# Bf16 products of zeros ahead of the TensorE stages of two phases, in a three-phase kernel on eight cores

## The chip, the cores and the metric

The kernel runs on one Trainium2 chip, on all 8 NeuronCores at once (two dies of four). Each core takes two of the sixteen sequences; the cores don't exchange anything. The time is device microseconds of the slowest core. Before the change it is 973.1 us, the median of three runs (966.48 to 975.96).

## The reference

The input is x, 16 sequences x 1024 tokens x 256 features, f32. Four layers follow each other, each with a residual and a layer norm behind it:

```
x = layernorm(x + L0_attn(x))   # performer attention (16 heads of 16) and a GELU MLP 256-1024-256
x = layernorm(x + L0_ffn(x))    # x and weight rounded to a 6-bit grid in blocks of 32, then x @ w.T + bias
x = layernorm(x + L1_attn(x))   # delta rule, 4 heads of 64, in chunks; two causal filters; a gate; Wo
x = layernorm(x + L1_ffn(x))    # GELU MLP 256-2048-256, weighted by the sum of two expert weights
```

L1_attn makes q, k, v by projection, a four-tap causal convolution and silu, normalises q and k per head, and for each block of tokens solves a unit lower triangular system of 32 x 32 blocks: `inv = (I + tril(beta k k^T, -1))^-1`. A state S of 64 x 64 per head is carried along the sequence: `u = inv (beta v) - inv (beta k) S`, `o = q S + tril(q k^T) u`, `S = S + k^T u`. Beside this v runs through two causal filters, of 5 and of 64 taps for each of the 256 channels. A gate, a small MLP on x and on statistics of the four candidates, mixes short filter, long filter, delta output and v. The expert weights of the last layer cover the first 1024 tokens, which is the first sequence; every core works the layer out for its first sequence, and core 0's is the one returned.

## The kernel before

The program has three phases, each a block of five engine programs with a barrier behind it. They share the eight PSUM banks (one bank is 128 partitions x 512 f32).

`phase_a` (up to about 434 us on the slowest core) does the first two layers and q, k, v of the third, in eight steps of 256 tokens. The change does not touch it.

`phase_bi` (434 to 576 us) is the middle phase. It does two jobs side by side. One goes over 16 steps of 128 tokens: load q, k and xb, turn xb (`turn_x`, job xT), beta, a GpSimd power that gives the scale of the keys, scaled keys `kn` on VectorE, turn them (`turn_k`, job kT), the gram matrices of 32 x 32 blocks (`gram`), masked into `i_below` and stored. Eight steps at a time the blocks are gathered from memory into `i_A`, 128 small systems side by side in the partitions, and VectorE inverts them in a chain of small products (`invert`, lines 1313 to 1322). The other job is the two filters: the taps are turned (`turn_taps`), VectorE splits them into bf16 parts (`take_taps`), `make_matrix` builds from them banded matrices by bf16 products with a shifted unit matrix (16 stages of 16 products), and `apply_filters` multiplies windows of v by them (16 stages of 16 f32 products, which the profile shows as 32). Windows are loaded and filtered rows stored by SyncE's queue, which also carries all loads and stores of the first job, in one order.

`phase_cd` (576 us to the end) is the last phase, 16 steps of 128 tokens, two lanes (the two sequences) in turn. In a step TensorE turns keys and queries (`turn_qk`, lines 2220 and 2221), makes the grams (`gram`, 2230), multiplies keys and state (`k_state`, stage kS, 2244), then goes four times through `solve` (2254, 32 x 32 blocks) and three times through `carry` (2268) in alternation: ScalarE copies each solved block to `c_u` (1862), VectorE subtracts each carried block from `c_z` (2019). Then follow `o_of` (stage o, 2278 and 2282) and `new_state` (dS, 2291), which the next step of the same lane needs. For two steps together come the gate (turn_x, base, statsT, pre, logits), then turned output and projection (oT, Wo), and from step 3 on, a group of two tiles at a time, the expert layer (moe_up 2347, moe_down 2364), whose products are 128 x 128 x 256 columns.

The order of all stages on every engine is one list, sorted by due times that are worked out from shares written in the code (`BI_SHARES`, `CD_SHARES`); each engine runs the stages that it has, in that order. A stage of TensorE opens a bank and then issues:

```
def open_bank(s, job, *read):
    b = plan.bank(s, job)
    for j in read:
        in_sbuf(pe, s, j)
    pe.wait_ge(bank_read[b], plan.free(s, job))
    return psum[b]
```

It waits until the inputs named in `read` have been copied to SBUF and until the bank's last content has been read. In some stages another wait stands behind it: turn_x of the middle phase waits for its load, both turnings of keys for the scaled keys, the first make_matrix for the split taps. A step's load in the middle phase waits, from step 8 on, for the scaled keys of eight steps before.

Of the kernel before, what the change touches and what calls it, by code (L numbers as in the profile page):

```python
# [14 lines left out]
P = 128  # L15
# [139 lines left out]


def constants(nc, ctx):

    def sb(name, shape):
# [5 lines left out]
        "neg_half": sb("neg_half", [P, 16]),  # L165
        "half": sb("half", [P, 16]),
    }
    wrote = ctx.enter_context(nc.semaphore("constants_written"))
    with nc.Block() as block:
        @block.gpsimd  # L170
        def _(pool):
            pool.memset(k["ident"][:], 0.0)
            pool.memset(k["keep_causal"][:], 1.0)
# [780 lines left out]


def phase_bi(nc, w, k, scratch, batches, banks):

# [74 lines left out]
    with ExitStack() as ctx:  # L1032
# [328 lines left out]
        def _(pe):  # L1361
            ident = k["ident"]

            def open_bank(s, job, *read):
# [11 lines left out]
            def turn_x(s):  # L1376

                if s == 0:
                    pe.wait_ge(landed, 16 * (1 + 2 * K2))
                dst = open_bank(s, "xT")  # L1380
                pe.wait_ge(x_in[s % LOADS], 48 * (uses(s, LOADS) + 1))
                for c in range(C):
                    ins = pe.transpose(dst[:, c * P:(c + 1) * P], x_b[s][:, c * P:(c + 1) * P], ident[:])
                fill(ins, s, "xT")
# [8 lines left out]
            def turn_k(s):  # L1393

                dst = open_bank(s, "kT")
                pe.wait_ge(S["kn_ready"], seq(s))
                for r in range(PAIRS):
                    ins = pe.transpose(dst[:, r * P:(r + 1) * P], kn[s][:, r * P:(r + 1) * P], ident[:])
                fill(ins, s, "kT")

            def gram(s):

                dst = [open_bank(s, "G0", "kT"), open_bank(s, "G1")]
                for r in range(PAIRS):
                    for b in range(BLOCKS):
# [7 lines left out]
            def turn_taps(s):  # L1413

                pe.wait_ge(landed, 16 * (1 + 2 * K2))
                dst = open_bank(s, "taps")
                for n in range(K2):
                    for c in range(C):
                        ins = pe.transpose(dst[:, (n * C + c) * P:(n * C + c + 1) * P],
                                           taps[:, c, n].rearrange("p t k -> p (t k)"), ident[:])  # L1420
                fill(ins, s, "taps")

            def make_matrix(s):

                g, m = s // MADE, 2 * (s % MADE)
                dst = [open_bank(s, "made0"), open_bank(s, "made1")]
                if s == 0:
                    pe.wait_ge(parts_made, 1)
# [9 lines left out]
            def apply_filters(s):  # L1438
# [4 lines left out]
                if q == 0:  # L1443
# [3 lines left out]
                    pe.wait_ge(window_in[g % 2], 16 * window_dmas * (g // 2 + 1))  # L1447
                dst = open_bank(s, "out")
                for n in range(CH_PER_BANK):
                    for side in range(SIDES):  # L1450
# [21 lines left out]
               "turn_logits", "softmax")  # L1472
CD_MOE_LATE, CD_MOE_UP, CD_MOE_DOWN = 0.699, 2.212, 2.051


def phase_cd(nc, w, k, scratch, out, out_moe, batches, banks):
# [80 lines left out]
    with ExitStack() as ctx:  # L1557
# [629 lines left out]
        def _(pe):  # L2187
            ident = k["ident"]

            def open_bank(s, job, *read):  # L2190
# [11 lines left out]
            def turn_x(s):  # L2202

                dst = open_bank(s, "xT")
                for lane in range(LANES):
                    r = s - s % LANES + lane
# [6 lines left out]
            def turn_qk(s):  # L2213

                sl = s % SLOTS
                dst = open_bank(s, "qkT")
                pe.wait_ge(N["kn_ready"], seq(s))
                for r in range(PAIRS):
# [5 lines left out]
            def gram(s):  # L2224

                dst = [open_bank(s, "G0", "qkT"), open_bank(s, "G1")]
                for r in range(PAIRS):
                    for o in range(2):
# [6 lines left out]
            def k_state(s):  # L2235
# [4 lines left out]
                if tile_of[s]:  # L2240
                    in_sbuf(pe, step_of[lane_of[s], tile_of[s] - 1], "dS")
                dst = open_bank(s, "kS", "qkT")
                for r in range(PAIRS):
                    ins = pe.matmul(dst[:, r * P:(r + 1) * P], qkT[s % SLOTS][:, r, 0], state[:, lane_of[s], r],  # L2244
# [3 lines left out]
            def solve(b):  # L2248

                def stage(s):  # L2250
                    sl, rows = s % SLOTS, slice(b * CUT, (b + 1) * CUT)
                    dst = open_bank(s, f"solve{b}", f"carry{b}" if b else "kS")
                    for h in range(H):
                        ins = pe.matmul(dst[rows, h * DH:(h + 1) * DH], inverse[sl][rows, h], z[sl][rows, h],  # L2254
# [4 lines left out]
            def carry(b):  # L2259

                def stage(s):
                    sl, rows = s % SLOTS, slice(b * CUT, (b + 1) * CUT)
                    known = slice(0, b * CUT if b < 3 else P)
                    if b == 1:
                        in_sbuf(pe, s, "G1")
                    dst = open_bank(s, f"carry{b}", f"solve{b - 1}")
                    for h in range(H):
                        ins = pe.matmul(dst[rows, h * DH:(h + 1) * DH], grams[sl][known, h % 2, h // 2, 0, rows],  # L2268
# [4 lines left out]
            def o_of(s):  # L2273

                sl = s % SLOTS
                dst = open_bank(s, "o", f"solve{BLOCKS - 1}")
                for r in range(PAIRS):
                    pe.matmul(dst[:, r * P:(r + 1) * P], qkT[sl][:, r, 1], state[:, lane_of[s], r],  # L2278
# [7 lines left out]
            def new_state(s):  # L2286

                sl = s % SLOTS
                dst = open_bank(s, "dS")
                for r in range(PAIRS):  # L2290
                    ins = pe.matmul(dst[:, r * P:(r + 1) * P], kn[sl][:, r * P:(r + 1) * P],  # L2291
# [189 lines left out]
```

## Time and profile before

| | |
|---|---|
| median of three runs | 973.1 us |
| the profiled execution | 974.67 us |
| its span (slowest core, 3) | 972.7 us |
| spans of the eight cores | 946.9 to 972.7 us |
| TensorE busy | 802.8 us, 83% |
| VectorE busy | 581.9 us, 60% |
| ScalarE busy | 390.9 us, 40% |
| GpSimd busy | 274.9 us, 28% |
| moved by DMA | 57.71 MB |

The span runs from the first to the last instruction of the slowest core; some 2 us of the execution's time lie around it. Busy time of TensorE is the union of its products' times, whose ends are modelled. The granted clock (PEclk) is the share of full speed, 2.4 GHz, that TensorE was given; its low level, 0.50, is 1.2 GHz. An f32 product of the program shows as two records, a turning as one.

### The profile page before, as it was taken

What the parts mean: (1) busy time and instruction counts of PE and PEld (TensorE: products, weight loads), DVE (VectorE), ACT (ScalarE), POOL (GpSimd) and SP (SyncE); (2) the same over time, 40 slices, a digit from 0 to 9 for tenths busy, and PEclk for the clock granted to TensorE, in tenths of its full rate; (3) what the DMA queues carried; (4) which work ended last, traced back from release to release, by engine and by line L of the source; (5) the groups of instructions that cost most, each with busy time, mean ns of one, the idle gap of its engine ahead of it and who ended that gap; (6) DMA issues with size and microseconds to landing.
All of it is one profiled execution on the core that took longest, in us unless ns stands there. A gap on an engine that the chain in (4) does not pass through costs nothing. (4 is left out here: it accounts for less than half of the span.)

```text
span 972.7 us, 16777 instructions; the slowest of 8 cores (946.9 to 972.7 us)
## 1 busy us (share of the span) xinstructions
PE 802.8 (83%) x6088; PEld 664.6 (68%) x6088; DVE 581.9 (60%) x1801; ACT 390.9 (40%) x863; POOL 274.9 (28%) x490
## 2 busy tenths in 40 slices
PE   3697999999999988455988308989899999998876
PEld 2576887878787867345877306777677787776765
DVE  0477488676767575543336753658877687776420
ACT  1242353626262624334553101153455446536541
POOL 2022231212121212102752010215444353454430
PEclk9799999888888889667565655566789999998998
DMA  6100001010101010028986787620303113000000
GB/s 171 57 1 1 23 12 44 12 44 12 44 11 33 12 34 11 33 75 192 178 156 107 115 132 195 183 55 2 82 3 81 50 44 84 12 1 23 11 22 11
DMA packets 127585, 57.71 MB, mean 59 GB/s; under 512 B 88784, under 2 KB 126480, under 8 KB 127248
## 3 DMA queue, kind: packets, MB, share of 16 engines
q1 hardware_dynamic: 127504, 56.63, 25.3%
q8 instruction: 50, 0.82, 0.3%
q14 instruction: 31, 0.25, 0.1%
HBM read 38.69 MB, written 17.92 MB: 58 GB/s over the span
## 5 line engine op out<-in xcount | busy, mean ns | idle before, releaser
L409 POOL TENSOR_TENSOR a_shift<-a_mean_var,a_eps 128x2 f32<-128x2 f32 x32 | 6.5, 204 | 310.9 <-DVE a_mean_var L673 310.9
L690 DVE SCALAR_TENSOR_TENSOR a_cv<-a_raw,a_taps,a_cv 128x256 f32<-128x256 f32 x144 | 68.1, 546 | 8.2 <-ACT a_cv L556 7.3
L1781 POOL TENSOR_TENSOR c_stats<-c_l2sq,half 128x16 f32<-128x16 f32 x16 | 46.7, 2921 | 74.4 <-DVE c_l2sq L2055 74.4
L2347 PE MATMUL c_bank<-c_moe_xT,c_moe_w 128*128 128x256 f32 x256 | 63.4, 400 | 1.1 <-ACT c_moe_xT L1937 1.1
L770 PE MATMUL a_bank<-a_w,a_hidden 128*128 128x256 f32 x256 | 61.9, 404 | 1.6 <-ACT a_hidden L538 1.6
L883 PE MATMUL a_bank<-a_turned,a_w 128*128 128x256 f32 x256 | 61.4, 402 | 1.3 <-ACT a_turned L494 1.3
L2364 PE MATMUL c_bank<-c_moe_w,c_moe_hidden 128*128 128x256 f32 x256 | 59.8, 385 | 0.0
L770 PEld LDWEIGHTS a_bank<-a_w,a_hidden 128*128 128x128 f32 x256 | 51.0, 202 | 12.1 <-ACT a_hidden L538 4.7
L883 PEld LDWEIGHTS a_bank<-a_turned,a_w 128*128 128x128 f32 x256 | 51.1, 202 | 9.3 <-ACT a_turned L494 1.8
L1862 ACT ACTIVATE c_u<-c_bank 32x256 f32<-32x256 f32 x64 | 24.0, 375 | 82.0 <-PE c_bank L2254 81.3
L2347 PEld LDWEIGHTS c_bank<-c_moe_xT,c_moe_w 128*128 128x128 f32 x256 | 49.6, 200 | 9.1 <-ACT c_moe_xT L1937 1.3
L2364 PEld LDWEIGHTS c_bank<-c_moe_w,c_moe_hidden 128*128 128x128 f32 x256 | 47.2, 190 | 7.2 <-issue 0.3
L1197 POOL TENSOR_TENSOR i_coef<-i_base,i_exponent 128x12 f32<-128x12 f32 x16 | 37.0, 2312 | 39.1 <-ACT i_base L1269 23.7
L2254 PE MATMUL c_bank<-c_z,c_inverse 32*32 32x64 f32 x512 | 41.7, 238 | 4.4 <-DVE c_z L2019 3.3
L650 DVE TENSOR_TENSOR a_masked<-a_bank,keep_causal 128x512 f32<-128x512 f32 x64 | 39.4, 678 | 9.2 <-PE a_bank L835 8.9
L2220 PE MATMUL c_bank<-ident,c_kn 128*128 128x128 f32 x32 | 11.5, 372 | 39.9 <-POOL c_kn L1788 39.9
L503 ACT ACTIVATE a_turned<-a_bank 128x512 f32<-128x512 f32 x24 | 14.4, 599 | 70.0 <-PE a_bank L751 67.3
L2254 PEld LDWEIGHTS c_bank<-c_z,c_inverse 32*32 32x32 f32 x512 | 32.5, 118 | 14.6 <-issue 5.8
L2268 PE MATMUL c_bank<-c_u,c_grams 32*32 32x64 f32 (+2 forms) x384 | 35.6, 244 | 7.7 <-ACT c_u L1862 4.6
L2019 DVE TENSOR_TENSOR c_z<-c_z,c_bank 32x256 f32<-32x256 f32 x48 | 20.2, 420 | 35.5 <-PE c_bank L2268 34.6
L2268 PEld LDWEIGHTS c_bank<-c_u,c_grams 32*32 32x32 f32 (+2 forms) x384 | 27.1, 122 | 19.2 <-issue 12.4
L2220 PEld LDWEIGHTS c_bank<-ident,c_kn 128*128 128x128 f32 x32 | 5.5, 173 | 44.3 <-issue 44.0
(303 smaller groups left out, 1990.0 us busy)
## 6 DMA issues: line engine op xcount, KB each, us to landing
c_moe_w<-in_moe_w SPq DMA_DIRECT2D x2, 2048.0 KB, 14.6
a_x<-in_x SPq DMA_DIRECT2D x8, 256.0 KB, 4.2
a_w<-in_w SPq DMA_DIRECT2D x2, 1024.0 KB, 9.8
scratch_xb<-a_xb SPq DMA_DIRECT2D x8, 256.0 KB, 2.4
scratch_q<-a_qkv_rows SPq DMA_DIRECT2D x8, 256.0 KB, 2.8
scratch_k<-a_qkv_rows SPq DMA_DIRECT2D x8, 256.0 KB, 3.2
scratch_v<-a_qkv_rows SPq DMA_DIRECT2D x8, 256.0 KB, 3.2
i_qk<-scratch_q SPq DMA_DIRECT2D x16, 128.0 KB, 4.4
```

The source lines that it names most:

```text
L650: ins = dve.tensor_tensor(masked[t][:, r], src[:].rearrange("p (h i) -> p h i", h=C * 2), k["keep_causal"][:, None, :].broadcast_to([P, C ...
L690: ins = dve.scalar_tensor_tensor(cv[s][:, n, c], raw[s][:, n, c, j:j + TOK], taps[:, n, c, j:j + 1], cv[s][:, n, c], ALU.mult, ALU.add)
L770: ins = pe.matmul(dst[:, t * D:(t + 1) * D], src[s][:, c, tile_cols(t)], weight[:, c], start=(c == 0), stop=(c == chunks - 1))
L883: ins = pe.matmul(dst[:, at:at + TOK], w1_sb[:, c, m * P:(m + 1) * P], x1nT[s][:, c], start=(c == 0), stop=(c == C - 1))
L1197: link(pool.tensor_tensor(coef[s][:], base[s][:], exponent[:], ALU.pow))
L1781: pool.tensor_tensor(stats[s % SLOTS][:, :, 0, :, 3], l2sq[s % SLOTS][:].rearrange("p (s h) -> p h s", s=SRC), k["half"][:].rearrange("p ( ...
L1862: done_with(act.activation(u_sb[s % SLOTS][rows].rearrange("p h d -> p (h d)"), src_[rows, 0:D], ACT.Copy), s, f"solve{b}")
L2019: done_with(dve.tensor_tensor(left, left, src_[rows, 0:D], ALU.subtract), s, f"carry{b}")
L2254: ins = pe.matmul(dst[rows, h * DH:(h + 1) * DH], inverse[sl][rows, h], z[sl][rows, h], start=True, stop=True)
L2268: ins = pe.matmul(dst[rows, h * DH:(h + 1) * DH], grams[sl][known, h % 2, h // 2, 0, rows], u_sb[sl][known, h], start=True, stop=True)
L2347: ins = pe.matmul(dst[:, n * TOK:(n + 1) * TOK], moe_w1[:, ch, m * P:(m + 1) * P], moe_xT[:, ch], start=(ch == 0), stop=(ch == C - 1))
L2364: ins = pe.matmul(dst[:, t * D:(t + 1) * D], moe_hidden[:, m, t * P:(t + 1) * P], moe_w2[:, m], start=(m == 0 and t == 0), stop=(m == M - ...
```

## The change

A new tile `still`, 128 x 512 bf16 zeros, is written at the start. A helper issues products of 128 of its columns with all 512 of them into the bank that a stage has just opened, before the stage's own products, which overwrite what they need. Two tables say how many for the first step and for each later one, and up to which step. In the middle phase that is 16 ahead of the turned taps, two ahead of each make_matrix, and one ahead of each apply_filters, turn_x, turn_k and gram, in all steps (112 in all). In the last phase it is 16 ahead of the first turn_qk, and one ahead of turn_qk (steps 1 to 5) and of kS, the four solves, the three carries, o and dS (steps 0 to 5), 81 in all. The calls for turn_x and gram of the last phase have no entry in the table and issue nothing.

```diff
+class Turning:
+    def __init__(self, pe, still, counts, steps):
+        self.pe, self.still, self.counts, self.steps = pe, still, counts, steps
+
+    def __call__(self, stage, s, bank):
+        first, later = self.counts.get(stage, (0, 0))
+        for _ in range(first if s == 0 else later if s < self.steps else 0):
+            self.pe.matmul(bank[:], self.still[:, 0:P], self.still[:], start=True, stop=True)
...
+        "still": ctx.enter_context(nc.sbuf_tensor("still", [P, BANK], BF16)),
...
+            pool.memset(k["still"][:], 0.0)
             pool.memset(k["ident"][:], 0.0)
...
+BI_TURNING = {"taps": (16, 0), "made": (2, 2), "out": (1, 1), "xT": (1, 1), "kT": (1, 1), "gram": (1, 1)}
+BI_TURNING_STEPS = 64
...
                 dst = open_bank(s, "xT")
+                turning("xT", s, dst)
                 pe.wait_ge(x_in[s % LOADS], 48 * (uses(s, LOADS) + 1))
...
                 dst = open_bank(s, "kT")
+                turning("kT", s, dst)
                 pe.wait_ge(S["kn_ready"], seq(s))
...
                 dst = [open_bank(s, "G0", "kT"), open_bank(s, "G1")]
+                turning("gram", s, dst[0])
...
                 pe.wait_ge(landed, 16 * (1 + 2 * K2))
                 dst = open_bank(s, "taps")
+                turning("taps", s, dst)
...
                 dst = [open_bank(s, "made0"), open_bank(s, "made1")]
+                turning("made", s, dst[0])
                 if s == 0:
                     pe.wait_ge(parts_made, 1)
...
                 dst = open_bank(s, "out")
+                turning("out", s, dst)
...
+CD_TURNING = {"turn_qk": (16, 1), "kS": (1, 1), "solve0": (1, 1), "carry1": (1, 1), "solve1": (1, 1), "carry2": (1, 1), "solve2": (1, 1), "carry3": (1, 1), "solve3": (1, 1), "o": (1, 1), "dS": (1, 1)}
+CD_TURNING_STEPS = 6
...
                 dst = open_bank(s, "qkT")
+                turning("turn_qk", s, dst)
                 pe.wait_ge(N["kn_ready"], seq(s))
...
                     dst = open_bank(s, f"solve{b}", f"carry{b}" if b else "kS")
+                    turning(f"solve{b}", s, dst)
                     for h in range(H):
...
                     dst = open_bank(s, f"carry{b}", f"solve{b - 1}")
+                    turning(f"carry{b}", s, dst)
```

## Rows read from the trace of the kernel before

**Rows 1.** The page: granted TensorE clock in 40 equal slices, tenths

```profile
PEclk9799999888888889667565655566789999998998
```

**Rows 2.** Spans of the cores: us, mean granted clock

```profile
core 3: 972.7 us, clock 0.821
```

**Rows 3.** Stretches of core 3: busy us and instructions by engine, PEclk, DMA share, GB/s

```profile
200.00:300.00 100.00, 97.20 (x577) 81.51 (x576) 65.94 (x162) 44.18 (x86) 19.05 (x38) 0.81 0.10 27
...
620.00:640.00 20.00, 19.54 (x109) 15.94 (x110) 12.88 (x64) 4.60 (x12) 4.23 (x3) 0.50 0.24 64
...
593.60:687.80 94.20, 89.38 (x610) 70.84 (x610) 60.04 (x243) 32.93 (x84) 26.87 (x29) 0.65 0.37 100
...
706.10:743.50 37.40, 35.51 (x274) 27.61 (x273) 26.83 (x106) 19.05 (x46) 17.37 (x30) 0.89 0.21 54
```

**Rows 4.** Chain that ended last, last phase: start us, us, what

```profile
589.20 3.60 DMA c_inverse<-scratch_inverse
...
619.97 0.41 PE c_bank L2220
...
622.01 2.01 PE c_bank L2230 x8
...
633.91 0.99 PE c_bank L2254 x8
...
634.90 0.41 PE c_bank L2220
...
730.94 1.06 PE c_bank L2230 x8
...
732.65 0.56 PE c_bank L2254 x8
```

**Rows 5.** Timeline of TensorE, middle phase: start us, us, operation, idle before

```profile
441.77 1.12 PE L1419 MATMUL i_bank<-ident,i_taps 128*128 128x128 f32 x4 [8.17 <-DMA i_taps<-in_fir_short]
...
457.74 1.06 PE L1433 MATMUL i_bank<-i_parts,i_shifts 128*96 128x128 bf16 x16
...
458.63 0.56 PE L1390 MATMUL i_bank<-i_Wb,i_xT 128*128 128x4 f32 x4
...
482.48 1.98 PE L1453 MATMUL i_bank<-i_window,i_matrix 96*64 96x64 f32 x32
...
498.13 2.03 PE L1453 MATMUL i_bank<-i_window,i_matrix 96*64 96x64 f32 x32
...
502.35 1.91 PE L1433 MATMUL i_bank<-i_parts,i_shifts 128*96 128x128 bf16 x16
```

**Rows 6.** Stretches of core 3, middle phase

```profile
455.00:460.00 5.00, 4.87 (x72) 4.56 (x74) 1.08 (x3) 3.53 (x8) 0.59 (x1) 1.00 0.93 246
...
482.50:492.70 10.20, 7.90 (x195) 7.09 (x194) 4.49 (x14) 5.29 (x15) 4.14 (x3) 1.00 0.94 171
...
492.70:513.20 20.50, 19.76 (x279) 18.01 (x280) 8.71 (x24) 11.28 (x26) 13.21 (x12) 0.50 0.88 157
...
498.00:526.90 28.90, 27.24 (x491) 24.28 (x492) 15.35 (x48) 12.93 (x32) 15.54 (x14) 0.56 0.82 158
```

**Rows 7.** Waits of TensorE, 385 to 590 us: total, times, longest

```profile
PE c_bank L2220 <- POOL c_kn L1788: 38.9, 1, 38.9
...
PE i_bank L1383 <- DMA i_xb<-scratch_xb: 5.3, 4, 2.6
```

**Rows 8.** Timeline of SyncE's queue, middle phase

```profile
464.40 1.04 SPq L1125 DMA_DIRECT2D i_qk<-scratch_q  x1
...
540.31 2.29 SPq L1142 DMA_DIRECT2D i_A<-scratch_below  x1
```

**Rows 9.** Timeline of VectorE, middle phase

```profile
462.05 0.42 DVE L1291 TENSOR_TENSOR i_kn<-i_qk,i_coef 128x256 f32<-128x256 f32 x1 [1.38 <-POOLq L1199]
...
546.48 1.23 DVE L1313 TENSOR_TENSOR i_T<-i_unit,i_A 128x1024 f32<-128x1024 f32 x1 [3.73 <-DMA i_A<-scratch_below]
```

**Rows 10.** Timeline of GpSimd, start of the middle phase

```profile
436.93 0.52 POOL L1202 MEMSET i_taps<- 128x512 f32 x1 [24.47 <-POOLq L236]
```

More of the change, by code:

```diff
@@ L1362, in _ @@
             ident = k["ident"]
+            turning = Turning(pe, k["still"], BI_TURNING, BI_TURNING_STEPS)
             def open_bank(s, job, *read):
@@ L2188, in _ @@
             ident = k["ident"]
+            turning = Turning(pe, k["still"], CD_TURNING, CD_TURNING_STEPS)
             def open_bank(s, job, *read):
@@ L2204, in turn_x @@
                 dst = open_bank(s, "xT")
+                turning("turn_x", s, dst)
                 for lane in range(LANES):
@@ L2226, in gram @@
                 dst = [open_bank(s, "G0", "qkT"), open_bank(s, "G1")]
+                turning("gram", s, dst[0])
                 for r in range(PAIRS):
@@ L2242, in k_state @@
                 dst = open_bank(s, "kS", "qkT")
+                turning("kS", s, dst)
                 for r in range(PAIRS):
@@ L2276, in o_of @@
                 dst = open_bank(s, "o", f"solve{BLOCKS - 1}")
+                turning("o", s, dst)
                 for r in range(PAIRS):
@@ L2289, in new_state @@
                 dst = open_bank(s, "dS")
+                turning("dS", s, dst)
                 for r in range(PAIRS):
```

## Prediction, made before the changed kernel ran

> **What bounds the kernel now.** I read the profile in this order. First the slices of the page: the row of the granted clock [rows 1] is near full speed while the first phase runs and again from about three quarters of the span; between, from the middle phase to well into the last phase, it stands at 5 to 7 tenths. Then the spans of the cores: core 3 is the slowest with 972.7 us [rows 2], and the profile is of that core. Then stretches of the last phase [rows 3]. From 593.60 to 687.80 us, which is steps 1 to 5 of its sixteen, the busy share of TensorE is 89.38 of 94.20 us, VectorE has 60 us and the DMA engines a share of 0.37, and the mean granted clock is 0.65; a piece of it, 620 to 640 us, is at 0.50 throughout. From 706.10 to 743.50, where the dense products of the expert layer come in, the clock is 0.89. Last the chain of waits [rows 4]: from 593.5 to about 685 us nearly all its pieces are TensorE's. Eight products of line 2230 take 2.01 us at the low level and 1.06 at the high one, eight of line 2254 take 0.99 and 0.56. So this stretch is bound by TensorE, and about two thirds of it runs at 1.2 GHz instead of 2.4. A whole step at the low level, from one line-2220 product to the next step's, is 634.90 - 619.97 = 14.93 us.
>
> The middle phase is another case. TensorE's clock is low there too [rows 6], but the DMA engines are busy for 0.82 to 0.94 of the time, TensorE waits four times for rows of xb to land [rows 7], and the end of the phase goes through the queue of SyncE: the second set of blocks is gathered at 540.31 us [rows 8], VectorE starts on it at 546.48 [rows 9], and its chain of small products ends the phase near 576.
>
> **The price of one added product.** Sixteen bf16 products of 128 columns (2048 in all) start at 457.74 and the next operation starts at 458.63 [rows 5]: 0.89 us, with the clock at 1.00 [rows 6]. An added product has 512 columns, a quarter: 0.22 us at the high level. The same sixteen take 1.91 us in place of 1.06 at 502.35, with the clock at 0.50, so at the low level it is 0.22 x 1.91 / 1.06 = 0.40, or 0.44 if it doubles in full. No row shows a 512-column product by itself; I take 0.22 and 0.43.
>
> **The last phase.** The change adds 81 products: 16 ahead of the first turning of q and k, 5 ahead of the next five, and one ahead of each of ten stages in six steps. The 16 are issued before the wait for the scaled keys, in which TensorE stands still for 38.9 us [rows 7]; only what lies behind the phase's start at 576.3 can be used, 6 us against 16 x 0.43 = 6.9. The excess of 0.9 costs nothing, because step 1 cannot start before c_inverse lands at 589.20 + 3.60 = 592.8 [rows 4], and TensorE has gaps before that; the four products of step 0 up to there go into the same gaps. If that cover were gone they would cost 0.9 + 1.7 us. The other 61 (six of step 0, eleven in each of five steps) stand behind the waits of their stages and ahead of the real products, so each of them delays its stage in full: 61 x 0.22 = 13.4 us at the high level.
>
> What may come back is the clock. The busy time of the stretch is worth 89.4 x 0.65 = 58.1 us at full clock, and 4.8 us are waits that don't scale. With the added products the stretch takes (58.1 + 13.4) / c + 4.8, where c is the mean granted clock after the change. That is 76.3 us for c = 1.00 (17.9 less than now), 114.8 for c = 0.65 (20.6 more), and as much as now for c = 0.80. So everything hangs on c, and the trace of before has no row with such a mixture. The nearest rows: from 620 to 640 us narrow products (32 x 32 blocks, 32 or 64 rows) with wide ones every few us between them stay at 0.50; where dense 128 x 128 products of 2 us stand between the same narrow stages, from 706 us on, the mean is 0.89 [rows 3] and then near 1 [rows 1]. An added product is dense but short, a ninth of those 2 us, so the mixture lies between the two. I take c in the middle, 0.83 to 0.85: 71.5 / 0.85 + 4.8 = 88.9 us, **5.3 us less**. Bounds: -17.9 and +20.6. When the clock is high the next to be late is VectorE's work between solve and carry and ScalarE's copy of c_u, some 0.4 us each, which the other lane's products hide today; VectorE has 60 us of work in the stretch, so it does not bind at 89 us. Steps 6 and 7 get no products and their clock is left as it is. From step 8 on the schedule is the same; a gain made before is carried to the end.
>
> **The middle phase.** 112 products are added: 16 ahead of the turned filter taps, two ahead of each of 16 stages that make filter matrices, one ahead of each of 64 others. From 498.00 to 526.90 TensorE is busy for 27.24 of 28.90 us at 0.56 [rows 6]. Four groups of 32 filter products in it take 2.03 us each where the clock is low and 1.98 where it is high [rows 5], so 8.1 us don't scale. The other 19.1 are worth 10.7 at full clock; some 30 added products make it 10.7 + 6.6. Then the stretch takes 17.3 / c + 8.1 + 1.7: 27.1 us at c = 1 (1.8 less), 40.7 at 0.56 (11.8 more), 30.2 at 0.85 (1.3 more). A gain here buys nothing, since SyncE's queue issues without a pause up to 540; a loss counts beyond the 2 or 3 us for which the queue waits for the last blocks.
>
> The 16 ahead of the taps are issued when the taps have landed, at 441.77, after an idle gap of 8.17 us [rows 5]. Nothing hides them: VectorE splits the taps and TensorE makes matrices from them, and the first turning of x stands behind on TensorE. They cost 16 x 0.43 = 6.9 us at the low level, 3.5 at the high one; I take 5.3, and 1.7 for four of the first six ahead of the matrices (two are covered by VectorE's split). So the first scaled keys come at 469 instead of 462.05 + 0.43 us [rows 9], and SyncE's load of step 8, issued at 464.40 [rows 8], waits for them: 5 us late. The DMA engines are at 0.93 there [rows 6] with earlier transfers still queued, so most of it is hidden. I take +1.5 us for the whole phase, with bounds 0 and +12.
>
> **The rest.** One more memset in front of everything, half the bytes of the 0.52 us one of line 1202 [rows 10]: +0.3 us (0.2 to 0.5).
>
> **A rule weighed.** From 200 to 300 us this core is granted 0.81 with TensorE at 97% [rows 3], a third value beside the two levels. The Trainium skill (TensorE: Matmul & The Clock Gate, "Seeing it yourself" in Part 1) explains such a value by a current limiter of the die that trips when at least three cores run dense matmuls, and adds that all-zero operands don't trip it. By that rule the added products are harmless in this respect; without it, more dense work at 2.4 GHz could bring the last phase to 0.81. The last phase, dense as it is, has slices at or above 0.9 from its middle on [rows 1].
>
> **The sum.** -5.3 + 1.5 + 0.3 = -3.5 us. The profiled execution took 974.67 us, of which the span is 972.7, and would be 971.2. It lies 1.6 us above the median of 973.1, which gives **969.6 us**.
>
> **Rivals.**
> Full clock (0.20): the dense pieces are enough everywhere, c = 1.00. Last phase -17.9, middle phase and memset +1: 956 us. For it: the middle phase, too, is at 1.00 wherever dense bf16 products have just run [rows 5, 6]. Against: TensorE still pauses at every hand-over between solve and carry.
> Too little lift (0.18), the slower side: the added products are zeros, or too short, and the clock of steps 1 to 5 stays below 0.80, the point from which this decides. At 0.72 the last phase grows by 9.9 us and the middle phase by 4, 987 us; at the present 0.65 they grow by 20.6 and 8, 1002 us. For it: the stretch is already 95% busy and yet at 0.65, so busy time alone does not raise the clock, and products lie behind the waits, where they lengthen the chain. That the change does not do what it says would be this case.
> Late taps (0.12): the last phase comes out level, and the 7 us ahead of the first keys are not hidden by queued transfers: 973.1 + 7 = 980 us.
> Limiter (0.02): 100 us of the last phase at 0.81 in place of 1.00 take 100 / 0.81 - 100 = 23 us more, against the 3.5 gained: 993 us.
> The forecast, a clock between 0.80 and 0.95, has 0.48 and runs from 962 to 976.
>
> **How the numbers follow.** A change of about 1% (9.7 us) is what a measurement of this kernel can tell from none. Faster by more: the full-clock case and the lower end of the forecast, 0.20 + 0.10 = 0.30. Slower by more, above 982.8: 0.18 + 0.02 = 0.20. Within: 0.50. The range leaves out some 0.13 of the too-little-lift case above 990 and 0.05 below 953: 953 to 990.
>
> **What would show it.** In the profile after: the mean clock of the stretch from turning 1 to the end of the fifth step (0.65 now; above 0.80 if right), its length against 94.2 us, the added products' spacing (0.22 or 0.43), the stage prices back at 1.06 and 0.56. In the middle phase: the first keys near 469, the gather of set 1 within 3 us of its distance from the phase's start. I am wrong if the clock stays near 0.65, if the gather is late by more than 5 us, or if VectorE fills the shortened stretch.

## The result, and the profile after

The changed kernel takes 985.9 us, the median of six runs (977.6 to 1010.4), against 967.6 us for six runs of the kernel before (963.2 to 976.0). The ratio is **1.0142 with an interval of [1.0088, 1.0196]**: it is slower by 14 us, where the forecast was 3.5 us faster. (The ratio leaves out runs in which one die of the chip was clearly slower than the other, so it is smaller than the quotient of the two medians.) The profiled execution of the changed kernel took 978.6 us, only 4 us more than that of before (974.67), and this is misleading: in the execution of before, cores 2 and 3 reached the end of the first phase at 432 and 434 us, the other six at 412 to 419, while in that of after all eight reached it at 417 to 422. Executions differ in this way whatever the kernel, which is why the time of the slowest core scatters, and why the argument below goes by distances between the same two events, read on all eight cores of each trace.

The spans of the cores (us, mean granted TensorE clock), and the page's granted clock in 40 slices, which answer to [rows 1, 2]:

```profile
core 1: 976.7 us, clock 0.888
```

```profile
PEclk9799899999999997768997676679979999999988
```

The seven slices of the middle phase (from the eighteenth) read 6, 8, 9, 9, 7, 6, 7, where [rows 1] has 6, 7, 5, 6, 5, 6, 5. Steps 1 to 5 of the last phase come next with 6, 6, 7, 9, where 5, 5, 6, 6 stood.

Here are three stretches of core 1 of the changed kernel: the turning of step 1 to the turning of step 6 in the last phase, the first scaled keys to the gather of the second set of blocks, and the last product of the first phase to the turned taps. The columns are those of [rows 3]:

```profile
584.60:674.80 90.20, 83.41 (x542) 58.08 (x542) 45.54 (x190) 25.87 (x68) 17.52 (x13) 0.69 0.37 106
453.50:534.10 80.60, 71.53 (x1246) 54.91 (x1247) 39.88 (x120) 35.37 (x89) 37.81 (x30) 0.94 0.75 129
417.20:432.90 15.70, 5.83 (x16) 2.23 (x17) 1.61 (x8) 0.59 (x1) 3.60 (x8) 0.53 0.57 135
```

The same three stretches between the same events, on core 3 of the kernel before:

```profile
593.60:671.00 77.40, 73.04 (x489) 57.90 (x489) 45.70 (x191) 25.86 (x68) 17.57 (x13) 0.61 0.44 121
462.00:540.30 78.30, 69.49 (x1192) 63.42 (x1191) 38.53 (x117) 35.92 (x87) 37.73 (x30) 0.63 0.84 147
433.60:441.80 8.20, 0.03 (x2) 0.03 (x1) 1.61 (x8) 0.60 (x1) 3.60 (x8) 0.50 0.50 132
```

The clock of the middle phase rose from 0.63 to 0.94 between these two cores (0.72 to 0.94 in the mean of eight), and that stretch is no shorter. In the last phase 54 added products (a record of one is missing) go with a stretch of 90.2 us in place of 77.4. The third stretch has nearly doubled. The means over the eight cores of each trace, in us:

| distance | before | after |
|---|---|---|
| end of the first phase to the turned taps | 7.9 | 14.8 |
| turned taps to the first scaled keys | 20.3 | 20.6 |
| first scaled keys to the gather of set 1 | 76.7 | 77.3 |
| gather of set 1 to the turning of step 1 | 52.4 | 51.4 |
| turning of step 1 to turning of step 6 | 76.9 (74.2 to 81.3) | 85.3 (77.2 to 90.2) |
| turning of step 6 to turning of step 8 | 35.8 | 35.4 |
| turning of step 8 to turning of step 15 | 139.9 | 140.0 |
| turning of step 15 to the end | 126.8 | 126.8 |

The differences are +6.9, +0.3, +0.6, -1.0, +8.4, -0.4, +0.1 and 0: 14.9 us together, against the 14 of the ratio. All of the loss is in two places.

**At the start of the middle phase.** TensorE's timeline on core 1 (start us, us, operation, idle before), which answers to the first of [rows 5]:

```profile
427.06 6.01 PE L167 MATMUL i_bank<-still 128*128 128x512 bf16 x16 [9.91 <-DMA i_taps<-in_fir_short]
432.91 0.60 PE L1443 MATMUL i_bank<-ident,i_taps 128*128 128x128 f32 x4
```

The taps are in memory at 427.06 and are turned 5.85 us later, since the sixteen products stand between. About 1 us of the 6.9 is something else: on average the last load of taps is issued 6.3 us behind the end of the first phase instead of 5.3, and lands later by as much. From there on the delay goes through whole. VectorE's first scaled keys and the gather in SyncE's queue, on the same core, answer to [rows 8, 9]:

```profile
453.49 0.42 DVE L1310 TENSOR_TENSOR i_kn<-i_qk,i_coef 128x256 f32<-128x256 f32 x1 [1.38 <-POOLq L1218]
...
534.06 1.27 SPq L1161 DMA_DIRECT2D i_A<-scratch_below  x1
```

The queue of SyncE did not hide the delay. Its longest waits (total us, times, longest) between the first keys and the gather in the changed kernel:

```profile
SPq L1155 <- DVEq L1324: 10.0, 6, 3.6
SPq L1160 <- DMA scratch_below<-i_below: 4.8, 2, 2.4
```

and in the kernel before, core 3:

```profile
SPq L1136 <- DVEq L1305: 4.0, 2, 3.6
SPq L1141 <- DMA scratch_below<-i_below: 3.2, 2, 1.8
```

In both, the queue waits for blocks that VectorE has masked, in the changed kernel for longer. That the stretch is paced by the supply of blocks step by step, which starts with the first keys, is read from these waits and argued; what the traces show is that the distance from the keys to the gather did not shrink when the keys came later.

**In steps 1 to 5.** TensorE's timeline on core 1:

```profile
606.10 0.39 PE L167 MATMUL c_bank<-still 128*128 128x512 bf16 x1
606.32 0.61 PE L2279 MATMUL c_bank<-c_state,c_qkT 128*128 128x128 f32 x4
608.57 0.39 PE L167 MATMUL c_bank<-still 128*128 128x512 bf16 x1 [1.64 <-DVE c_z L2049]
608.89 0.63 PE L2290 MATMUL c_bank<-c_z,c_inverse 32*32 32x64 f32 x8
609.98 0.61 PE L167 MATMUL c_bank<-still 128*128 128x512 bf16 x1 [0.47 <-ACT c_u L1892]
610.52 1.06 PE L2305 MATMUL c_bank<-c_u,c_grams 128*32 128x64 f32 x8
611.52 0.61 PE L167 MATMUL c_bank<-still 128*128 128x512 bf16 x1
612.06 1.06 PE L2290 MATMUL c_bank<-c_z,c_inverse 32*32 32x64 f32 x8
```

Read the starts. Ahead of the wide kS stage an added product holds the next one up by 606.32 - 606.10 = 0.22 us, as forecast. Ahead of a narrow solve it is 608.89 - 608.57 = 0.32 us at the high level and 612.06 - 611.52 = 0.54 at the low one, not 0.22 and 0.43. The product itself stands behind a wait for `c_z` of 1.64 us. Core 3 of the kernel before has none such in steps 1 to 5, and the longest on any of its cores is 1.4 us. And within this one step the clock falls back: eight solve products take 0.63 us at 608.89 and 1.06 at 612.06.

### The profile page after: what moved, and what is told of

Its sections match the earlier page's. It is cut to its first block and busy times, and to the rows that moved or that the text cites. A ratio compares the mean times of both kernels' runs of the same rounds, so it can differ in the third digit from the quotient of the medians.

```text
span 976.7 us, 17127 instructions; the slowest of 8 cores (963.2 to 976.7 us)
## 1 busy us (share of the span) xinstructions
PE 808.4 (83%) x6281; PEld 644.1 (66%) x6281; DVE 582.6 (60%) x1801; ACT 389.2 (40%) x863; POOL 275.4 (28%) x491
## 5 line engine op out<-in xcount | busy, mean ns | idle before, releaser
L167 PE MATMUL c_bank<-still 128*128 128x512 bf16 x81 | 36.8, 489 | 36.3 <-PEq L1051 26.5
L785 PE MATMUL a_bank<-a_w,a_hidden 128*128 128x256 f32 x256 | 58.9, 389 | 3.1 <-ACT a_hidden L553 3.1
L898 PE MATMUL a_bank<-a_turned,a_w 128*128 128x256 f32 x256 | 57.0, 381 | 1.3 <-ACT a_turned L509 1.3
L785 PEld LDWEIGHTS a_bank<-a_w,a_hidden 128*128 128x128 f32 x256 | 49.0, 194 | 12.7 <-ACT a_hidden L553 6.1
L167 PE MATMUL i_bank<-still 128*128 128x512 bf16 x112 | 42.8, 432 | 16.9 <-DMA i_taps<-in_fir_short 9.9
L898 PEld LDWEIGHTS a_bank<-a_turned,a_w 128*128 128x128 f32 x256 | 48.2, 191 | 8.1 <-ACT a_turned L509 1.8
L167 PEld LDWEIGHTS c_bank<-still 128*128 128x128 bf16 x81 | 9.4, 117 | 48.4 <-issue 36.6
```

Source lines behind the costliest of these rows:

```text
L167: self.pe.matmul(bank[:], self.still[:, 0:P], self.still[:], start=True, stop=True)
L785: ins = pe.matmul(dst[:, t * D:(t + 1) * D], src[s][:, c, tile_cols(t)], weight[:, c], start=(c == 0), stop=(c == chunks - 1))
L898: ins = pe.matmul(dst[:, at:at + TOK], w1_sb[:, c, m * P:(m + 1) * P], x1nT[s][:, c], start=(c == 0), stop=(c == C - 1))
```

## The experiments

All distances are means over the eight cores of the trace, in us; "the stretch" is turning 1 to turning 6. Granted clock c and TensorE's busy time B give its work at full clock, W = B x c, and what is not busy is idle, I; the stretch is W / c + I. The kernel before has W 44.1, c 0.61, I 4.9; after has W 57.9, c 0.75, I 8.1. For one core the sum holds by construction; what makes it useful is that W belongs to the program: on the eight cores of the kernel before it is 43.1 to 44.9, though their clocks run from 0.56 to 0.66. The intervals of the ratios are 0.7 to 2.2% wide, and five of nine hold 1.00, so the distances decide.

**Each half alone, and the taps.** The first has the tables of the middle phase alone, the second the same without the 16 ahead of the taps, the third nothing but those 16, issued before the wait for the taps:

```diff
# e1_middle_only
-CD_TURNING = {"turn_qk": (16, 1), "kS": (1, 1), ...}
+CD_TURNING = {}
# e2_middle_no_taps, besides
-BI_TURNING = {"taps": (16, 0), "made": (2, 2), ...}
+BI_TURNING = {"made": (2, 2), ...}
# e3_taps_early: BI_TURNING = {"taps": (16, 0)}, CD_TURNING = {}, and
-                pe.wait_ge(landed, 16 * (1 + 2 * K2))
                 dst = open_bank(s, "taps")
                 turning("taps", s, dst)
+                pe.wait_ge(landed, 16 * (1 + 2 * K2))
```

> The added products of the middle phase alone; the last phase gets none. Theory T1 (the 16 products ahead of the turned taps are paid in full, the other 96 cost and bring nothing): 7 us slower than before, 1.007, with the first turned taps 15 us behind the first phase's end instead of 8, and the distance from there to the gather of set 1 unchanged at about 97 us. Rival R1 (the 96 others bring a gain that pays for part of it, or cost more themselves): the distance from the taps to the gather differs by more than 3 us from the kernel before, and the time lies within 4 us of before or over 11 us above it.

> The added products of the middle phase without the 16 ahead of the taps; none in the last phase. T1: the same time as before within 2 us, though the granted clock from the first scaled keys to the gather of set 1 rises from about 0.7 to above 0.9. R1 (the higher clock is worth something here, or the 96 products cost): at least 3 us faster or slower than before.

> Only the 16 products of the taps, moved ahead of the wait for the landed taps, into the idle gap of 8 us; nothing else is added. T1 (they cost because they stand behind the landing): no slower than before, 0 to 1 us either way, turned taps 8 us behind the first phase's end as before. Rival R2 (products before the phase's first real work cost wherever they stand, for instance because they outlast the gap or hold the bank): 2 us or more slower.

| | end of phase to turned taps | taps to first keys | keys to gather | ratio |
|---|---|---|---|---|
| before | 7.9 | 20.3 | 76.7 | |
| e1_middle_only | 14.5 | 20.5 | 75.3 | 1.0232 [1.0174, 1.0290] |
| e2_middle_no_taps | 7.6 | 21.9 | 77.3 | 1.0071 [1.0012, 1.0129] |
| e3_taps_early | 9.0 | 19.5 | 77.0 | 1.0014 [0.9966, 1.0061] |

TensorE's timeline in e2_middle_no_taps (core 2) and then in e3_taps_early (core 0):

```profile
426.52 1.11 PE L1443 MATMUL i_bank<-ident,i_taps 128*128 128x128 f32 x4 [7.67 <-DMA i_taps<-in_fir_short]
```

```profile
420.61 5.30 PE L167 MATMUL i_bank<-still 128*128 128x512 bf16 x16 [3.33 <-PEq L251]
426.69 0.66 PE L1443 MATMUL i_bank<-ident,i_taps 128*128 128x128 f32 x4 [0.78 <-DMA i_taps<-in_fir_short]
```

Without the sixteen the distance is back at 7.6. With them in the idle gap, ahead of the wait, TensorE is done when the taps land, and the turning itself is short (0.66 against 1.11 us), as the clock is up. So the 7 us come from where the products stand, not from their number. The other 96 products raise the clock, and in this trace bring nothing for the time: the first keys come 1.6 us later and the gather is no nearer. The stretch from first keys to gather in e2_middle_no_taps (core 2):

```profile
448.30:528.40 80.10, 71.15 (x1275) 58.28 (x1294) 40.38 (x122) 35.20 (x89) 37.61 (x30) 0.96 0.82 141
```

The clock is 0.96 and the mean distance 77.3, against 76.7 at about 0.7 before; in this comparison TensorE doesn't bound the phase (more on this under e9_all_early). The last phase stays as it was in all three (stretch 76.5, 77.5 and 76.6). The ratio of e1 is larger than its distances account for: the turning of step 1 is only 4 us further from the end of the first phase than before (161.5 against 157.3). Four of its cores left the first phase at 433 to 438 us in the profiled execution, and I don't read more into it.

**The last phase alone, with one product per stage and with two.**

```diff
# e4_last_only
-BI_TURNING = {"taps": (16, 0), "made": (2, 2), ...}
+BI_TURNING = {}
# e5_last_two, besides
-CD_TURNING = {"turn_qk": (16, 1), "kS": (1, 1), "solve0": (1, 1), ...}
+CD_TURNING = {"turn_qk": (16, 2), "kS": (2, 2), "solve0": (2, 2), ...}
```

> The added products of the last phase alone; none in the middle phase. Theory T2 (61 products at 0.22 to 0.53 us in the chain, and a clock that rises only to about 0.75 in steps 1 to 5): 7 to 9 us slower than before, 1.008, the stretch from the second to the seventh turning of keys 85 us instead of 77. Rival R3 (the last phase's loss came from what the middle phase left, for instance another phase of the clock or later transfers): within 3 us of before.

> Two added products ahead of each stage of the last phase's list instead of one; none in the middle phase. Theory T2 (the clock follows the share of dense work; one product per stage stops at a mean of 0.73 to 0.75, and each costs its price whether or not the clock follows): mean clock of steps 1 to 5 at or above 0.90, the stretch from the second to the seventh turning 84 to 90 us, no longer than with one product although 55 more are issued. Rival R4 (the added products can't lift the clock further, something else holds it down): clock below 0.80 and the stretch at 100 us or more.

e4_last_only: ratio 1.0263 [1.0228, 1.0298], stretch 89.0, the middle phase as before. Both are more than the 1.008 and the 85 us that were expected. Taken as they stand the ratios of e1 and e4 would make the two halves 22 and 25 us, against 14 for both at once, so they don't size the halves; why they are so large is open. The last phase of e4 is the same program as that of the changed kernel, where the stretch was 85.3: means of eight cores differ by some 4 us from one execution to the next. The stretch on its cores 4 and 7:

```profile
590.90:685.00 94.10, 82.02 (x533) 59.42 (x542) 46.79 (x194) 25.84 (x68) 16.89 (x13) 0.69 0.36 99
```

```profile
569.80:649.50 79.70, 70.44 (x543) 49.70 (x543) 46.70 (x194) 25.74 (x68) 16.89 (x13) 0.84 0.42 118
```

The same program is granted 0.69 on one core and 0.84 on another, and takes 94.1 and 79.7 us. The work is nearly the same: 82.02 x 0.69 = 56.6 and 70.44 x 0.84 = 59.2. The fast one is what the prediction had as its forecast, a clock of 0.84, and it is still 2.8 us above the 76.9 of before, for its idle time is 9.3 us. TensorE's waits there (core 7):

```profile
PE c_bank L167 <- DVE c_z L2049: 5.7, 4, 1.6
PE c_bank L167 <- ACT c_u L1892: 2.3, 5, 0.5
```

and in the kernel before in the same stretch, on core 3, where the wait for `c_z` is missing, and on core 2, where it is short:

```profile
PE c_bank L2268 <- ACT c_u L1862: 2.3, 5, 0.5
```

```profile
PE c_bank L2254 <- DVE c_z L2019: 1.4, 1, 1.4
```

e5_last_two: the stretch on its cores 2 and 0:

```profile
599.40:684.40 85.00, 77.70 (x586) 50.24 (x595) 46.17 (x191) 25.73 (x68) 17.07 (x13) 0.89 0.38 107
```

```profile
581.40:660.60 79.20, 73.61 (x597) 46.90 (x597) 46.20 (x191) 25.79 (x68) 17.08 (x13) 0.96 0.43 118
```

Two products lift the mean clock to 0.90 (W 70.4, I 6.0) and the stretch is 84.2: about what one product gives (89.0 here, 85.3 in the changed kernel), and 7 us more than none. Even at 0.96 it is 79.2. The ratio of 1.0014 [0.9923, 1.0106] is too wide to deny or confirm those 7 us. More filling does buy clock; the filling eats it.

**Ones in place of zeros.** `pool.memset(k["still"][:], 1.0)`, otherwise e4_last_only.

> As with the last phase's products alone, but the added operand holds ones instead of zeros, in both roles; every product written is overwritten as before. T2 (the clock follows what is issued, not the data): mean clock of steps 1 to 5 0.69 to 0.80 and the stretch 80 to 94 us, as with zeros. Rival R5 (zeros count for less, so the lift was too small): clock above 0.85 and the stretch below 80 us.

Its stretch is 84.4 (77.1 to 94.0), with clocks of 0.69 to 0.84; of two runs there is no ratio. Its cores 4 and 0:

```profile
583.10:677.10 94.00, 81.96 (x533) 59.30 (x542) 46.80 (x194) 25.84 (x68) 16.88 (x13) 0.69 0.36 101
```

```profile
579.40:656.50 77.10, 70.32 (x543) 49.44 (x543) 45.51 (x190) 25.73 (x68) 17.52 (x13) 0.84 0.43 122
```

The lowest and the highest clock of the eight cores are those that zeros gave (0.69 and 0.84), with nearly the same lengths, and the mean of 0.78 is little above the 0.73 and 0.75 of two executions with zeros. That products of zeros don't count as work falls. Both operands are constant, though; a product of changing data was not tried.

**Ahead of the waits.** The same products in the same number, issued when the bank is free and before the wait for the stage's input, in kS, solve, carry and o:

```diff
# e7_last_early
-            def open_bank(s, job, *read):
+            def open_bank(s, job, *read, early=None):
                 b = plan.bank(s, job)
+                pe.wait_ge(bank_read[b], plan.free(s, job))
+                if early:
+                    turning(early, s, psum[b])
                 for j in read:
                     in_sbuf(pe, s, j)
-                pe.wait_ge(bank_read[b], plan.free(s, job))
```

> The last phase's products alone, issued ahead of the waits for the stage's inputs, as soon as the bank is free, instead of behind them. T2 (most of the stretch has no idle time, so a product costs its price wherever it stands): the stretch 80 to 90 us, TensorE's idle time in it lower by 2 to 5 us. Rival R6 (standing behind the waits is what makes them cost, by lengthening the chain of solve and carry): the stretch at 77 us or less.

The stretch is 78.5 (75.3 to 80.6), ratio 1.0076 [0.9967, 1.0186]: less than the 80 to 90 and more than the 77 that were expected. Core 0, and TensorE's timeline on it:

```profile
579.60:660.20 80.60, 75.08 (x543) 52.29 (x543) 45.69 (x189) 25.74 (x68) 17.51 (x13) 0.78 0.43 119
```

```profile
606.84 0.39 PE L167 MATMUL c_bank<-still 128*128 128x512 bf16 x1
607.15 0.63 PE L2290 MATMUL c_bank<-c_z,c_inverse 32*32 32x64 f32 x8
```

The work is what it was (W 58.2), and so is the price ahead of a narrow stage, 0.31 us. What changed is idle, 9.0 to 6.5, and the clock, 0.73 to 0.81, for TensorE now fills its pauses with the products instead of adding them behind. That is 10.5 us of the 12.1 that e4 lost. It brings the kernel back to where it was and no further.

**Only ahead of wide stages.** Ten products in a step, two each for turning, grams, kS, o and dS: `CD_TURNING = {"turn_qk": (16, 2), "gram": (2, 2), "kS": (2, 2), "o": (2, 2), "dS": (2, 2)}`.

> Last phase alone, two added products ahead of each stage with wide products (turning, gram, kS, o, dS) and none ahead of solve and carry: ten per step instead of eleven. Theory T3 (ahead of a narrow stage an added product costs 0.31 to 0.53 us because the 32-row weights load behind it, against 0.22 to 0.43 ahead of a wide one): the stretch 75 to 80 us at a mean clock of 0.75 to 0.82, level with before. Rival R7 (the place does not matter, the number does): 85 to 90 us as with the last phase's eleven.

The stretch is 79.8 (W 55.4, c 0.77, I 7.3), the ratio 1.0026 [0.9930, 1.0121]. A product is cheaper in these places (W is 11.3 above before's for 50 products, 0.23 each, against 13.9 for 54), and outside the short loop of solve and carry it adds less idle time. But the gram, whose weights have 64 rows, is not cheap (core 0, at the high level):

```profile
614.51 0.60 PE L167 MATMUL c_bank<-still 128*128 128x512 bf16 x2
615.04 1.14 PE L2264 MATMUL c_bank<-c_qkT 64*128 64x256 f32 x8
616.11 0.61 PE L167 MATMUL c_bank<-still 128*128 128x512 bf16 x2
616.55 0.61 PE L2279 MATMUL c_bank<-c_state,c_qkT 128*128 128x128 f32 x4
```

Two products hold kS up by 0.44 us and the gram by 0.53, so the one next to the gram costs 0.31. The clock is about that of e4 (0.73), so the place inside that loop was not what raised it.

**All of it ahead of the waits**, the middle phase's taps as in e3 and the last phase as in e7.

> All products of the change, but those of the taps ahead of the wait for the landed taps and those of the last phase's kS, solve, carry and o ahead of the waits for their inputs. T1 and T2 (the two losses of the change are 7 us ahead of the taps and the products behind waits in the chain): turned taps 9 us behind the first phase's end instead of 15, the stretch of the last phase 76 to 81 us instead of 85, together 12 to 15 us faster than the change and within 5 us of the kernel before. Rival R8 (the two mend each other's effects only in part, or the 96 other products of the middle phase cost): 8 us or more slower than before.

The turned taps are at 8.7 and the gather at 76.3, the stretch is 79.0 (c 0.81). With the same 193 products as the changed kernel, the distances up to the turning of step 15 add up to about 4 us more than before, not 15; behind it lie 2.7 more, where two cores took 134 us instead of 128. Its median is 998.6 us of six runs beside 988.4 of 17 runs of the kernel before on that chip, too scattered for a ratio: no gain shows, and that it comes within 5 us of the kernel before is not shown by the times either.

This trace also reopens the middle phase. From the first keys to the gather, the kernels without products in that stretch took 76.7 us (before), 77.0 (e3) and 75.8 (e4), but 81.0, 81.9, 82.0 and 80.7 (e5 to e8) and 81.9 and 81.3 (e10 and e11, below), with the same instructions; those with products took 77.3 (after), 75.3 (e1), 77.3 (e2) and 76.3 here. e10 and e11 ran on the same chip as e9, and need 110.2 and 109.7 us from the end of the first phase to the gather where e9 needs 106.6. Core 2 of e9 and of e10:

```profile
474.10:551.10 77.00, 75.57 (x1221) 57.62 (x1220) 38.25 (x116) 34.97 (x87) 37.56 (x30) 0.80 0.79 142
```

```profile
479.40:560.80 81.40, 60.76 (x1185) 54.86 (x1184) 38.27 (x116) 34.57 (x87) 38.05 (x30) 0.75 0.80 143
```

So where the untouched middle phase is at its slow value, the products may give 3 to 5 us back. It is one trace with them against two without, the clocks of these two cores hardly differ, and the cause of the two values was not looked for: it stays open.

**Products where TensorE pauses.** Ten a step ahead of the waits (that of dS in e11 stands behind its wait), none at the turnings, the solves and the second carry: two at the grams, one each at kS and o, three each at the first and last carry; in steps 0 to 7, and then in all sixteen with one of the grams' two moved to dS.

```diff
# e10_gaps8, on top of e7
-CD_TURNING = {"turn_qk": (16, 1), "kS": (1, 1), "solve0": (1, 1), ...}
-CD_TURNING_STEPS = 6
+CD_TURNING = {"gram": (2, 2), "kS": (1, 1), "carry1": (3, 3), "carry3": (3, 3), "o": (1, 1)}
+CD_TURNING_STEPS = 8
# e11_gaps16
+CD_TURNING = {"gram": (1, 1), "kS": (1, 1), "carry1": (3, 3), "carry3": (3, 3), "o": (1, 1), "dS": (1, 1)}
+CD_TURNING_STEPS = 16
```

> No products in the middle phase. In the last phase, steps 0 to 7, products only where TensorE is about to wait: three ahead of the inputs' waits of carry1 and of carry3, two ahead of gram's, one ahead of kS's and of o's. T4 (a product is free while TensorE would wait anyway, and ten placed there raise the clock as much as eleven spread out): mean clock of steps 1 to 5 0.80 or more, the stretch 70 to 76 us against 77 before, the next two steps 32 to 35 us against 36, in all 3 to 9 us faster than before. Rival R9 (the queue of the engine runs ahead so that the place does not matter): the stretch 80 us or more.

> As the kernel with products in the gaps, but in all sixteen steps, with one ahead of gram and one ahead of dS. T4: the stretch 70 to 76 us, steps 6 and 7 32 to 35 us; from step 8 on, where the clock is at 0.98 already, each of ten products per step costs 0.22 us unless a wait covers it, so the seven steps take 5 to 15 us more than 140, and the whole is level with before or slower. Rival R10 (the dense part has enough waits to hide them): 3 us or more faster than before.

e10: stretch 78.5, ratio 1.0084 [0.9987, 1.0180]; e11: stretch 78.3, ratio 1.0323 [1.0227, 1.0419]. Both miss the 70 to 76 that I expected of them, and the clock of 0.78 the 0.80; e11's runs are so scattered that its ratio is not to be leaned on. Cores 0 and 6 of e10:

```profile
614.70:688.40 73.70, 65.46 (x529) 46.74 (x538) 45.09 (x189) 25.60 (x68) 17.30 (x13) 0.85 0.46 127
```

```profile
614.90:697.30 82.40, 75.58 (x530) 54.37 (x539) 45.31 (x189) 25.72 (x68) 17.34 (x13) 0.72 0.41 114
```

The core that is granted 0.85 beats the mean of 76.9 of before, the one with 0.72 loses 5.5; the other six lie between, and all run the same program. The slowest of eight counts, so a gain on some cores doesn't arrive. Steps 6 and 7 with products go from 35.8 to 34.4 us. In e11 the steps from 8 on (core 0) have:

```profile
710.30:860.60 150.30, 145.62 (x1120) 111.95 (x1133) 103.63 (x397) 75.00 (x180) 62.96 (x112) 0.99 0.16 43
```

Before, that distance was 139.9 at a clock already near full. There is nothing left to lift, and 70 more products cost 10.9 us, 0.16 each; the rest of the 0.22 presumably falls into TensorE's pauses.

## Why the prediction was wrong

The number lies inside the range, but the sign is wrong: -3.5 us forecast, +14 measured. Of the rivals, too little lift and late taps came true together; the prediction priced each with the other absent (987 and 980).

**What bounds the kernel.** Right for the last phase, which followed TensorE's clock and work. The middle phase didn't follow them in the kernels measured first (e1 to e4); e9 leaves it open.

**The clock of steps 1 to 5.** This is the step that failed first. I set c "in the middle, 0.83 to 0.85" between a row without dense products and one with 2 us of them; it came out at 0.75 on average, below the break-even of 0.80. And 0.83 to 0.85 is not the middle of the rows it names: between 0.50 (620 to 640 us) and 0.89 to 1.00 (706 us on) [rows 1, 3] that is 0.70 to 0.75, with which the prediction's own formula gives 71.5 / 0.75 + 4.8 = 100.1 us, 6 more than before. The middle of its own rows would have forecast a loss; the value put in did not follow from them. Two of the eight cores came near it (0.81 and 0.83) and two stood at 0.69, so the level exists, but the mean doesn't reach it. The working had no row for such a mixture; the stretch's own row, 0.65, was used only for the rival.

**The price of an added product.** Mis-sized. Predicted 0.22 and 0.43; measured 0.22 ahead of kS but 0.32 and 0.54 ahead of solve and carry, the majority of the stages. The work of the stretch grew by 57.9 - 44.1 = 13.8 us for 54 products, 0.26 each, where 54 x 0.22 = 11.9 was the sum.

**The waits.** The formula kept 4.8 us of waits fixed. They grew from 4.9 to 8.1, and the wait for `c_z`, 3.3 us on core 1 of after and 5.7 on core 7 of e4, is the largest of them. The prediction named it and priced it at nothing.

Put together for the measured distance: the forecast's own terms give (44.1 + 11.9) / 0.84 + 4.9 = 71.6 us. The right work makes it 73.8, the right waits 77.0, the right clock 57.9 / 0.75 + 8.1 = 85.3. So the clock is 8 us of the miss, the waits 3 and the price 2. With all but the clock right, after equals before only at 57.9 / (76.9 - 8.1) = 0.84: the forecast's own clock would have brought nothing.

**The products ahead of the taps.** The price was about right (5.3 forecast, 5.85 in the timeline). That the first keys came 7.1 us later, as forecast (7.0), is partly luck: the 1.7 us set down for the products ahead of the matrices came out at 0.3, and 1 us of later landing taps, which had no term, filled the place. The cover was wrong: "most of it is hidden" is refuted by e1, e2 and e3. The working read [rows 8] as the load of step 8; counted again from the first of the queue's loads, the one at 464.40 is that of step 6. The DMA engines' share of 0.93 [rows 6] was that of 5 us, but it went on like this, so busy DMA engines are no cover:

```profile
460.00:480.00 20.00, 18.30 (x295) 17.18 (x292) 8.02 (x25) 11.13 (x30) 15.33 (x13) 0.55 0.95 172
480.00:500.00 20.00, 16.95 (x302) 15.22 (x300) 7.66 (x23) 10.96 (x27) 10.41 (x9) 0.76 0.92 168
```

Nor does the queue issue "without a pause up to 540": it waits for masked blocks twice, once for 3.6 us. What follows the taps moved with them: the turning of step 1 is 6.7 us further from the end of the first phase (164.0 against 157.3), where 1.5 was the forecast.

**The rest of the middle phase.** Right as far as after, e1 and e2 go: a clock of 0.94 buys nothing there, the 96 other products cost between 0 and 2 us. e9 beside e10 and e11 leaves room for a gain of 3 to 5 us. **The memset.** 0.3 us forecast; the profile has `still` written at 0.80 us and the next memset starts at 1.26, so it costs 0.46. **Steps behind the fifth.** Right, within 0.5 us.

**The rule weighed.** The Trainium skill (TensorE: Matmul & The Clock Gate, "Seeing it yourself" in Part 1) says that operands of zeros or ones don't trip the current limiter. The trace agrees as far as it goes: in e11, with ten products of zeros in each step, core 0 is granted 0.99 from step 8 on, and all eight cores 1.00 from 740 to 840 us. Before, that part was near full clock too [rows 1], so the case is a weak one. In e9 six cores stand at 0.80 or 0.81 through the middle phase, beside the added zeros, but they were at that level already in the first phase, which has none.

## What to carry to other kernels

A product added to raise the clock is paid for first: put work at full clock, idle time and clock side by side (W / c + I), and see which c it needs before asking whether it gets it. Place such products ahead of the wait that follows, where the engine stands anyway; behind the wait each one delays its stage, and if it stands at the head of a phase the delay goes through to the end. Where another chain paces the phase, a higher clock on TensorE need not be worth anything, however good the slices look; and before a phase is called indifferent to it, see how far the phase scatters without the change (here 75.8 to 82.0 us).

## What the runs showed of the hardware that I had not expected

**A product costs half again as much ahead of a stage that doesn't use the whole array.** 0.31 to 0.32 us at the high level ahead of solve (32 x 32), carry (32 columns) and gram (64 rows), against 0.22 ahead of kS and dS (128 x 128). That the load of the narrow weights is the reason was argued, not tested.

**One program, many outcomes for the clock.** The stretch is granted 0.69 to 0.84 on the cores of one execution (e4: four at 0.69, three at 0.74, one at 0.84; e6 has values between as well), 0.72 to 0.85 in e10, with nearly the same work. What decides was not found.

**The third level can come on two cores of a die alone.** Core 3 of the kernel before is granted 0.81 from 200 to 300 us [rows 3], and core 0 of the same execution is not:

```profile
200.00:300.00 100.00, 91.52 (x678) 78.27 (x675) 77.68 (x196) 48.99 (x95) 21.26 (x43) 0.97 0.11 35
```

Cores 2 and 3 share the late end of their first phase (432.4 and 433.6 us); cores 0 and 1 of the same die end at 415.3 and 412.2. It costs a core some 17 us of a phase that the change doesn't touch, more than the change does. The Trainium skill (TensorE: Matmul & The Clock Gate, "Seeing it yourself" in Part 1) has this level take the whole die; the trace of before differs, with two of a die's four cores at it and a third at 0.97, and the measurement decides. It is not always so: in e10 all eight cores were at that level for part of the same 100 us (mean clocks of 0.82 to 0.89), and their first phases ended at 447 to 455 us. Its core 0:

```profile
200.00:300.00 100.00, 97.18 (x589) 81.87 (x589) 68.22 (x169) 45.48 (x89) 19.56 (x40) 0.82 0.09 27
```
